# Second attention of a two-layer gated stack computed per head group instead of over folded 1232-column matrices, and expert loops written out

## The diff under test

The second attention gets functions of its own. Queries are projected per tile (one more product), scores are four products with 32 rows each (one for four heads) against a block of 308 columns of keys, and the probabilities of a group are transposed in three chunks, twelve transposes in all. Values are twelve products with 32 columns each, and the sums of the exponentials are twelve more products of the same form with a matrix of ones and zeros; VectorE takes the reciprocal of these 128 columns and multiplies the 128 columns of the value product, and one more product applies the output weights. The parts that built folded matrices are gone; a smaller key block is built on GpSimd and a smaller value block on TensorE and VectorE after the first experts. The scaling and adding of the second and later groups of rows moves from VectorE to GpSimd. The expert loops are written out, load all expert numbers before the first slot, and the ring of gathered and result rows has eight buffers instead of four. The first attention keeps its form.

```diff
--- before.py
+++ after.py
+GROUPS, HG = 4, H1 // 4
+CHUNKS = ((0, P), (P, P), (2 * P, HG * NKEY - 2 * P))
...
+        def pool_key_block(pool):
+
+            pool.wait_ge(blk.kept, 1)
+            for b in range(B):
+                keys = slice(b * NKEY, (b + 1) * NKEY)
+                nc.gpsimd.tensor_tensor(by_head(key_block, b), spread(k1_t[:, keys], [P, HG, NKEY], 1),
+                                        spread(kc("head_in_group"), [P, HG, NKEY], 2), ALU.mult).then_inc(blk.keys, 1)
+
+            pool.wait_ge(prep.turned, B * 2)
+            for b in range(B):
+                keys = slice(b * NKEY, (b + 1) * NKEY)
+                nc.gpsimd.tensor_copy(by_head(ctx_by_head, b), spread(c_t[:, keys], [P, HG, NKEY], 1)
+                                      ).then_inc(blk.keys, 1)
+
...
+        def pe_values(pe):
+
+            pe.wait_ge(ffn[0].y, LAYERS[0].slots)
+            pe.wait_ge(ffn[0].hid, LAYERS[0].slots)
+            pe.wait_ge(blk.keys, 2 * B)
+            for b in range(B):
+                for j, (first, n) in enumerate(CHUNKS):
+                    last = nc.tensor.matmul(ps[0:n, b, j * D:(j + 1) * D], ctx_by_head[:, b, first:first + n],
+                                            wqkvo1_sb[:, 2, :], start=True, stop=True)
                 last.then_inc(blk.made, 1)
...
+        def value_rows(j):
+            return kc("value_rows", CHUNKS[j][1])[:, j * P:(j + 1) * P]
+
+        def dve_values(dve):
+
+            nc.vector.tensor_scalar(wout1_g[:, :], wqkvo1_sb[:, 3, :], gate_t[:, 1:2], None, ALU.mult
+                                    ).then_inc(blk.values, 1)
+            for b in range(B):
+                dve.wait_ge(blk.made, b + 1)
+                for j, (first, n) in enumerate(CHUNKS):
+                    nc.vector.tensor_tensor(value_block[0:n, b, j, :], ps[0:n, b, j * D:(j + 1) * D], value_rows(j),
+                                            ALU.mult).then_inc(blk.values, 1)
+
...
+        heads = LAYERS[1].heads
+        mix_ps, q_ps = ps[:, 6, 3 * P:4 * P], ps[:, 6, 2 * P:3 * P]
+        heads_ps, sums_ps, logit1_ps = ps[:, 7, 0:P], ps[:, 7, P:2 * P], ps[:, 7, 2 * P:2 * P + E]
+        SECOND_STEPS = range(-1, NT + 4)
...
+            for t in range(0, NT + 4):
+                i = one(t - 3)
+                if i is not None and i >= DVE_NORMS:
+                    dve.wait_ge(s.xo, NT + i)
+                    norm_b(dve, nc.vector.tensor_scalar, i, NT)
+                i = one(t)
+                if i is not None:
+                    dve.wait_ge(s.scores, 2 * NT + i + 1)
+                    for half in range(2):
+                        h = slice(8 * half, 8 * half + 8)
+                        scores = ps[:, 2 * half:2 * half + 2, 0:HG * NKEY].rearrange("p g (h k) -> p g h k", k=NKEY)
+                        nc.vector.tensor_reduce(mx[:, h].rearrange("p (g h) -> p g h", g=2), scores, AX.X,
+                                                ALU.max).then_inc(s.max, 1)
+                    if i >= 1:
+                        dve.wait_ge(s.exp, NT + i)
+                    for half in range(2):
+                        h = slice(8 * half, 8 * half + 8)
+                        scores = ps[:, 2 * half:2 * half + 2, 0:HG * NKEY].rearrange("p g (h k) -> p g h k", k=NKEY)
+                        dve.wait_ge(s.max, NT + 2 * i + half + 1)
+                        nc.vector.tensor_tensor(
+                            sub[:, half * 8 * NKEY:(half + 1) * 8 * NKEY].rearrange("p (g h k) -> p g h k", g=2, k=NKEY),
+                            scores, spread(mx[:, h].rearrange("p (g h) -> p g h", g=2), [P, 2, HG, NKEY], 3),
+                            ALU.subtract).then_inc(s.sub, 1)
+                i = one(t - 1)
+                if i is not None:
+                    dve.wait_ge(s.pv, NT + i + 1)
+                    nc.vector.reciprocal(sums_rec[:, :], sums_ps).then_inc(s.rec, 1)
+                    dve.wait_ge(s.rec, NT + i + 1)
+                    if i >= 2:
+                        dve.wait_ge(s.mixed, i - 1)
+                    nc.vector.tensor_tensor(heads_t[:, i % 2, :], heads_ps, sums_rec[:, :], ALU.mult
+                                            ).then_inc(s.normed, 1)
...
+                for j, (first, n) in enumerate(CHUNKS):
+                    if j == 2:
+                        i = one(t + 1)
+                        if i is not None:
+                            act.wait_ge(s.q, i + 1)
+                            if i >= 2:
+                                act.wait_ge(s.scores, 2 * NT + i - 1)
+                            nc.scalar.copy(q_t[:, i % 2, :], q_ps).then_inc(s.q_t, 1)
+                    i = one(t - 1)
+                    if i is not None:
+                        if i >= 1:
+                            act.wait_ge(s.pv, NT + i)
+                        turn = N_TURNS * i + j
+                        act.wait_ge(s.turned, 2 * NT + turn + 1)
+                        nc.scalar.copy(probs_t[0:n, GROUPS * j:GROUPS * (j + 1), :],
+                                       ps[0:n, 4 + turn % 2, :].rearrange("p (g n) -> p g n", n=P)
+                                       ).then_inc(s.probs_t, 1)
...
+        def pool_rows(pool, b):
+            s, t = att, slice(b * TPB, (b + 1) * TPB)
+            pool.wait_ge((s.y0, s.y1, s.y2, s.y3)[b], 16)
+            nc.gpsimd.tensor_tensor(base[:, t, :], base[:, t, :], spread(coef[:, 0, t], [P, TPB, D], 2),
+                                    ALU.mult).then_inc(s.base_pool, 1)
+            pool.wait_ge(s.base_pool, 2 * b - 1)
+            nc.gpsimd.tensor_tensor(base[:, t, :], base[:, t, :], res[:, t, :], ALU.add).then_inc(s.base_pool, 1)
+
...
+        def pe_second(pe):
+            s = att
+
+            def turn_probs(i, j):
+                turn = N_TURNS * i + j
+                first, n = CHUNKS[j]
+                if turn >= 2:
+                    pe.wait_ge(s.probs_t, 2 * NT + turn - 1)
+                for g in range(GROUPS):
+                    last = nc.tensor.transpose(ps[0:n, 4 + turn % 2, g * P:(g + 1) * P],
+                                               expd[i % 2][:, g * HG * NKEY + first:g * HG * NKEY + first + n], ident)
+                last.then_inc(s.turned, 1)
+
+            pe.wait_ge(blk.keys, B)
+            pe.wait_ge(blk.values, N_VALUES)
+            for t in SECOND_STEPS:
+                i = one(t)
+                if i is not None:
+                    b = i // TPB
+                    pe.wait_ge(s.q_t, i + 1)
+                    if i >= 1:
+                        pe.wait_ge(s.sub, 2 * NT + 2 * i)
+                    for g in range(GROUPS):
+                        mask_row = slice(32 * g, 32 * g + 1)
+                        nc.tensor.matmul(ps[:, g, 0:HG * NKEY], kcb("ones")[mask_row, :],
+                                         spread(drop[mask_row, b, :], [1, HG, NKEY], 1), start=True, stop=False)
+                    for g in range(GROUPS):
+                        last = nc.tensor.matmul(ps[:, g, 0:HG * NKEY], q_t[group(g), i % 2, :],
+                                                key_block[group(g), b, :], start=False, stop=True)
+                    last.then_inc(s.scores, 1)
+
+                pe.wait_ge(s.q_t, below(t + 1))
+                pe.wait_ge(s.xo_t, NT + below(t - 4))
+                pe.wait_ge(s.res, NT + below(t - 2))
+                i = one(t - 2)
+                if i is not None:
+                    pe.wait_ge(s.normed, NT + i + 1)
+                    nc.tensor.matmul(mix_ps, heads_t[:, i % 2, :], wout1_g[:, :], start=True, stop=True
+                                     ).then_inc(s.mixed, 1)
+                i = one(t + 1)
+                if i is not None:
+                    pe.wait_ge(s.xn, NT + i + 1)
+                    nc.tensor.transpose(xn_ps, xn[:, i % 2, :], ident).then_inc(s.xn_turned, 1)
+                i = one(t - 4)
+                if i is not None:
+                    pe.wait_ge(s.xo, NT + i + 1)
+                    nc.tensor.transpose(xo_ps, xo[:, i % RING, :], ident).then_inc(s.xo_turned, 1)
+                i = one(t - 1)
+                if i is not None:
+                    pe.wait_ge(s.exp, NT + i + 1)
+                    turn_probs(i, 0)
+                    turn_probs(i, 1)
+                i = one(t + 1)
+                if i is not None:
+                    pe.wait_ge(s.xn_t, NT + i + 1)
+                    pe.wait_ge(s.xo_t, NT + below(t - 3))
+                    nc.tensor.matmul(q_ps, wqkvo1_sb[:, 0, :], xn_t[:, i % 2, :], start=True, stop=True).then_inc(s.q, 1)
+                i = one(t - 1)
+                if i is not None:
+                    turn_probs(i, 2)
+
+                pe.wait_ge(s.normed, NT + below(t - 1))
+                pe.wait_ge(s.logit_out, NT + below(t - 4))
+                i = one(t - 4)
+                if i is not None:
+                    pe.wait_ge(s.xo_t, NT + i + 1)
```

(44 more changed lines are left out.)

## The computation

```python
# second attention: queries = layernorm(x), keys = values = ctx (4, 77, 128)
q = jnp.einsum('bsd,hde->bhse', queries, Wq)      # H = 16, e = 8
k = jnp.einsum('bsd,hde->bhse', keys, Wk)
v = jnp.einsum('bsd,hde->bhse', values, Wv)
scores = jnp.einsum('bhqe,bhke->bhqk', q, k) / math.sqrt(HD)
scores = jnp.where(mask[:, None, None, :], jnp.float32(-1000000.0), scores)
attn = jax.nn.softmax(scores, axis=-1)
out = jnp.einsum('bhqk,bhke->bhqe', attn, v)
out = out.transpose(0, 2, 1, 3).reshape(queries.shape[0], queries.shape[1], H * HD)
x = x + jnp.tanh(g_xattn[1]) * (out @ Wo)
# experts, layer 0 (top 1): silu(x @ w1a) * (x @ w1g) @ w2
# experts, layer 1 (top 2): gelu(x @ W1 + b1) @ W2 + b2
```

## The kernel as it stood

| | us |
|---|---|
| median of 3 runs | 467.29 |
| lowest, highest | 464.36, 470.79 |
| the profiled execution | 464.92 |
| its span in the trace | 463.1 |

### One profiled run, no edit

One profiled execution on the slowest core, in us unless ns is written; L12 is line 12 of the kernel. 1 busy time (PEld: TensorE's weight loads), 2 busy tenths in 40 slices (PEclk: granted clock), 3 DMA queues, 4 the chain that ended last, 5 costly groups with the idle time before them and its releaser, 6 DMA issues.

```text
span 463.1 us, 8347 instructions
## 1 busy us (share of the span) xinstructions
PE 380.0 (82%) x2534; PEld 305.0 (66%) x2535; DVE 290.3 (63%) x780; ACT 198.5 (43%) x544; POOL 247.7 (53%) x227
## 2 busy tenths in 40 slices
PE   2879999977899999679999999987159988888800
PEld 1557888754899998225667676676049977777800
DVE  1668789865455554285877877774856654555424
ACT  3456777645223331533455464554514333332312
POOL 0398868602577764323446455350237777777721
PEclk9989999985899999997999999999559999999975
DMA  6790000000111110670000000000001111111153
GB/s 210 306 335 25 12 17 20 21 27 6 41 47 47 49 42 25 228 236 1 0 13 8 12 13 6 13 12 24 0 18 53 52 51 51 51 51 51 52 158 133
DMA packets 19347, 29.17 MB, mean 63 GB/s; under 512 B 4349, under 2 KB 11313, under 8 KB 19185
## 3 DMA queue, kind: packets, MB, share of 16 engines
q1 hardware_dynamic: 14625, 19.56, 13.0%
q0 software_dynamic: 3968, 8.13, 5.4%
q10 hardware_dynamic: 720, 1.05, 0.7%
HBM read 21.52 MB, written 7.21 MB: 62 GB/s over the span
## 4 chain that ended last, share of the span: by engine, by line
PE 48%; POOL 23%; issue 13%; DMA 5%; DVE 5%; ACT 4%; SPq 1%; POOLq 0%; DVEq 0%; ACTq 0%
PE ps L989 12%; PE ps L701 9%; PE ps L722 8%; POOL y_scratch L940 7%; POOL xg L933 6%; PE ps L999 5%; POOL work L619 4%; PE ps L663 4%; POOL xn L632 3%; PE ps L698 3%; DMA base<-y_scratch 2%; POOL xo L614 2%; DMA xg<-xn_scratch,ids_get 2%; PE ps L327 1%; PE ps L910 1%
## 5 line engine op out<-in xcount | busy, mean ns | idle before, releaser
L989 PE MATMUL ps<-xg_t,score_mat 128*128 128x128 f32 x680 | 90.9, 284 | 0.6 <-ACT xg_t L1014 0.3
L619 POOL TENSOR_TENSOR work<-work,rec 128x616 f32<-128x616 f32 (+1 forms) x30 | 52.0, 1733 | 65.6 <-DVE rec L506 65.6
L989 PEld LDWEIGHTS ps<-xg_t,score_mat 128*128 128x128 f32 x680 | 83.8, 198 | 2.3 <-issue 1.4
L940 POOL DMA_INDIRECT y_scratch<-y_out,ids_put x62 | 63.6, 1027 | 29.4 <-DVE y_out L1068 16.9
L933 POOL DMA_INDIRECT xg<-xn_scratch,ids_get x62 | 61.5, 992 | 31.0 <-issue 16.4
L701 PE MATMUL ps<-score_mat,xn_t 128*128 128x462 f32 (+1 forms) x160 | 68.7, 528 | 1.8 <-ACT xn_t L553 1.1
L999 PE MATMUL ps<-w_down,work 128*128 x496 | 65.2, 275 | 0.1
L722 PE MATMUL ps<-value_mat,probs_t 128*128 128x128 f32 (+1 forms) x480 | 60.8, 279 | 1.1 <-ACT probs_t L570 1.1
L999 PEld LDWEIGHTS ps<-w_down,work 128*128 128x128 f32 x496 | 60.2, 192 | 0.3 <-issue 0.3
L570 ACT COPY probs_t<-ps 128x512 f32<-128x512 f32 (+1 forms) x96 | 36.3, 430 | 51.2 <-PE ps L663 50.5
L722 PEld LDWEIGHTS ps<-value_mat,probs_t 128*128 128x128 f32 (+1 forms) x480 | 56.4, 192 | 2.0 <-ACT probs_t L570 1.4
(11 more groups left out here) (158 smaller groups left out, 519.4 us busy)
## 6 DMA issues: line engine op xcount, KB each, us to landing
shared<-in_w SPq DMA_DIRECT2D x1, 4096.0 KB, 18.8
xn_scratch<-xo SPq DMA_DIRECT2D x32, 64.0 KB, 1.6
shared<-in_w SPq DMA_DIRECT2D x1, 2048.0 KB, 10.3
base<-y_scratch SPq DMA_DIRECT2D x6, 256.0 KB, 3.7
res<-in_x SPq DMA_DIRECT2D x1, 1024.0 KB, 7.8
xg<-xn_scratch,ids_get POOLq DMA_INDIRECT x62, 2.6
y_scratch<-y_out,ids_put POOLq DMA_INDIRECT x62, 2.3
wkv_sb<-in_wkv SPq DMA_DIRECT2D x1, 512.0 KB, 4.0
```

Source lines behind the costliest of these rows:

```text
L619: tensor_tensor(e, e, spread(rec[:, i % 2, 1, 0:layer.heads], [P, layer.heads, NKEY], 2), ALU.mult).then_inc(att.probs, 1)
L940: pool.indirect_dma_start(y_dram, bass.IndirectOffsetOnAxis(ap=ids_put[:, j:j + 1].bitcast(U32), axis=0), y_out[:, j % RING, :], None).the ...
L989: last = nc.tensor.matmul(bank[:, c % 4 * P:(c % 4 + 1) * P], w_slot[:, q, c * P:(c + 1) * P], xg_t[:, q, :], start=True, stop=True)
```

## On the chip

Change in run time: -3.9%.

| | before | after |
|---|---|---|
| median us (10 runs each) | 465.95 | 449.93 |
| lowest to highest | 463.72 to 470.79 | 443.69 to 453.25 |
| span of the profiled execution | 463.1 | 449.0 |
| busy PE, DVE, ACT, POOL in the span | 380.0, 290.3, 198.5, 247.7 | 335.4, 280.2, 190.3, 214.1 |

The changed kernel takes 0.9614 of the time (95% interval 0.9563 to 0.9665). The difference of the medians is 16.0 us. Some executions of a kernel are slower than others, so the ratio compares fast ones alone, and the profiled execution of the changed kernel, 451.0 us, is not one of these.

What follows compares the result with a forecast made beforehand. The prediction took TensorE to bound the second attention's steady part. From 467 us it took 15 (steady part), 12 (fill) and 8 (first attention and routing), and added 5 (expert loops): 437 us, range 417 to 462.

Steps and rivals of the forecast that it cites:

- the steady part of the second attention: Second attention's tiles after the fill: from about 7.2 us a tile, limited by TensorE, to 6.2 us, so 15 us less.
- narrow products of different groups overlap: Second attention's 32-column products: groups of the array run in parallel, imperfectly; with perfect overlap TensorE needs 4 to 4.5 us.
- the strongest way to slower: Second attention's 32-column products run one after another: 11 us a tile, about 510 us in all; slower given 0.12.
- The fill: Start of second attention, 29 us with TensorE often idle: loses parts, POOL normalisation and five slower first steps, 12 us less.
- an allowance for waits: Second attention's steady tile: imperfect overlap and waits between the four engines, taken together as 6.2 us a tile.
- VectorE's 4.8 us a tile: Second attention's steady tile: VectorE loses the 1.43 us sum, gains a 128-wide reciprocal and product, needs about 4.8 us.
- TensorE's 4 to 4.5 us: Second attention's steady tile: TensorE's need with perfect overlap between groups of the array.
- First attention and routing: First attention loses its parts and mask builds, first routing two parts on its chain: 8 us less together.
- two parts of 2.0 and 1.9 us on the chain: First routing: these two parts lie on its chain and go; counted within the 8 us less with the first attention.
- Written-out expert loops: Both expert loops: no steady gain, starts delayed because all expert numbers load first (39 cost about 5 us); 5 us more.

## Afterwards

### Why the prediction was right in direction and half wrong in its sum

The kernel got 16 us faster (449.9 us against 465.95), where 30 us were forecast (437 us, range 417 to 462). The time lies in the range, but the largest term of the sum failed: the steady part of the second attention was to give 15 us and gave 1.0.

The gain has two main causes. The pipeline of the second attention is shorter: from the load of its rows to the end of the first tile's value products it takes 20.1 us instead of 31.3. And the first attention with its routing, which no longer build anything for the second, takes 7.4 us less. The steady part gave nothing for two reasons. The kernel before lost less there than its interior tiles suggest: 6.7 us a tile on average, not 7.2. And the tile after, 6.6 us on average, is held by a round trip between TensorE, VectorE and ScalarE: with the same work ordered so that it is broken, the kernel took 425.75 us.

- That narrow products of different groups overlap: right. 48 passes of 32 columns take 1.96 us, 0.041 us each, and a tile's four scores with their masks 0.78 us where nothing waits. The Trainium skill ("TensorEngine Tiling (Array Packing)", Overview) puts the most for four groups at 4 times; the trace stays below it, with 0.041 us a pass against 0.117 for a product of 128 columns, 2.9 times less. With the products issued group after group a pass took 0.148 us and the kernel 542.0 us. So the strongest way to slower, that the narrow products run one after another (about 510 us), did not come true for this order of the instructions, and would have for the other.
- The fill, 12 us less: measured 11.2. The first tile's value products start 9.5 us after its scores instead of 21.8. Before, the scores of three more tiles and the normalisation of 1232 columns by GpSimd stood between the two; now it is the scores of one more tile. This is read from the two chains, no run changed it alone. Before:

```profile
194.90 0.29 PE ps L698
...
206.47 2.26 POOL work L619
...
216.67 2.23 PE ps L722 x20
```

After:

```profile
189.31 0.45 PE ps L859 x4
...
198.78 1.29 PE ps L907 x24
```

- The steady part, 15 us less (7.2 us a tile to 6.2): measured 1.0. This is the step that failed, on both sides. Before, the first twelve spacings between the value products of two tiles are 7.0 to 7.3 us, but the last three only 4.3, 5.5 and 4.2, since their scores had been made ahead during the fill. The 15 tiles took 100.3 us and not 108, so the forecast counted the same work once in the fill and again here (7.7 us). After, the first twelve spacings take 79.1 us instead of 86.2, and the last three 20.1 instead of 14.0. The value products of the kernel before, end of its second attention:

```profile
302.74 2.48 PE L722 MATMUL ps<-value_mat,probs_t 128*128 128x128 f32 x20
307.02 2.48 PE L722 MATMUL ps<-value_mat,probs_t 128*128 128x128 f32 x20
312.53 2.48 PE L722 MATMUL ps<-value_mat,probs_t 128*128 128x128 f32 x20
316.70 2.48 PE L722 MATMUL ps<-value_mat,probs_t 128*128 128x128 f32 x20
```

- After, a tile takes 6.6 us on average instead of the 6.2 forecast (6.3 us over 15 tiles, 3.8 of them in three tiles with a stretch at half clock). The 6.2 was the busy time of each engine and an allowance for waits that named none of them. VectorE's 4.8 us a tile came true (73.3 us busy in 100, or 4.8 to 4.9 a tile, an estimate from that row). TensorE's 4 to 4.5 us were too low: with the work reordered a tile takes 5.20 us, all on TensorE at full clock. That the allowance came out near the true 6.42 us is in part luck, for what sets it is a circle: sums, reciprocal (0.96 us), product, logits, residual, and from there to the values and sums of the next tile either by the output product on TensorE, which stands ahead of the next transposes, or by the statistics and ScalarE, whose copies stand behind them. With 16 instead of 128 reciprocals computed (and so a wrong result) a tile fell from 6.42 to 5.72 us, exactly by the reciprocal's 0.70 us, and the kernel to 436.45 us. With the output product moved behind eight transposes and the residual with its statistics ahead of the reciprocal, a tile took 5.20 us. Which of the two moves gave how much was not tried.
- The drain was left out of the sum: it grew by 3.5 us. After the last sums the reciprocal, the output product, the residual, the norm and the router product of the last tiles follow one after another, with TensorE at half clock (0.50 from 302 to 308 us).
- First attention and routing, 8 us less: measured 7.4. With stand-ins for TensorE's parts put back the stretch of its tiles grew by 3.7 us and the first gather came 2.2 us later, with GpSimd's blocks put back 2.2 and 1.5 us; at the gather that is 3.7 of the 7.4 us. In the routing, where two parts of 2.0 and 1.9 us on the chain were to go, only about 1.6 us were gained. The cause of the remaining half of the 7.4 us was not tested.
- Written-out expert loops, 5 us more: the second experts took 5.2 us more, but the reason given (39 numbers loaded first) holds for a part only, so the match is luck. With the numbers loaded four at a time the first scatter came 0.9 us sooner after the first gather. Of the rest, 1.0 us more pass before the first scatter, 1.4 between first and last scatter and 1.9 between the last scatter and the load after it; their cause stays open. So does that of the end, where 5.8 us passed before between the last operation of VectorE and the end of the span and 2.4 us after.

### What to carry to other kernels

When work is taken from the busiest engine, the next bound can be, as here, not another engine's busy time but the longest circle of waits through several of them: follow the chain of waits through one steady tile of the changed order, with what each engine must finish before it hands back, and put what needs the slow answer behind work that doesn't. Look for a second way round as well: here two of them ended almost together, and to shorten one alone may give little. Where the fill is counted as a term of its own, take the steady part from the measured distance of first and last tile and not from the interior spacing times the tiles. Products of 32 columns on separate groups of the array paid here only when neighbouring instructions used different groups.

### What the runs showed of the hardware

- Products with 32 stationary columns issued group after group cost more than full ones: 0.148 us a pass against 0.117 for 128 columns (2.33 us for 20 passes), both with 128 moving columns in float32 and the clock at its full level. With the group changing at every product a pass took 0.041 us. The weight loads are not longer (mean 0.109 us for 32 columns, 0.192 for 128 in the value products before); the reason stays open.
- The reciprocal of 128x128 from PSUM took 0.958 us on VectorE and that of 128x16 0.258 us, while a product of 128x128 took 0.29 us: at this size the reciprocal takes over three times as long as the product.
- Stretches at half clock appeared among the tiles of the second attention while TensorE was busy 80.6 us in 100 (mean clock 0.95), and none with the reordered work (75.4 us in 78, clock 1.00) or with the shorter reciprocal (68.2 us in 75, clock 1.00). With the products issued group after group there were two again, each in a tile of 13.3 to 13.6 us instead of 12.2. Removing a wait so gave back more than the wait: 22.5 us with the reordered work, where the spacing alone accounts for 18.3.
